# A gated cross-attention and expert block on one core: another order of the first loads

## What was changed

The first half of ctx of batch 0 is issued first on SyncE, and the first piece of x on ScalarE's queue. The vectors of the cross stage follow, then the rest of ctx of batch 0, ctx of batch 1, and the other pieces of x. The other batches of ctx come next; W_hc, W_bar and the 27 vectors are issued behind the last of them. The statistics are taken in four groups of four batches: the first at the start, and the other three behind the work of batches 0, 1 and 2. ScalarE's wait for the vectors and its tanh move behind its copies of batch 0.

```diff
+GROUPS = 4
+GROUP = B // GROUPS
...
+def over_batches_from_four(eng, step):
+    for b in range(4):
+        step(b, b % 2)
+    with eng.Fori(2, B // 2 - 1) as i:
         step(2 * i, 0)
         step(2 * i + 1, 1)
     step(B - 2, 0)
     step(B - 1, 1)
...
 # SyncE (load_ctx is split into load_ctx_low, chunks 0 to 2, and load_ctx_high, chunks 3 to 5)
-                load_x(0)
+                load_ctx_low(0, 0)
                 for dst, src in ((w1_b[:, :], w_sim[0:D].partition_broadcast(S)),
...
                     sp.dma_start(dst, src).then_inc(cross_consts_loaded, 16)
...
-                load_ctx(0, 0)
-                for g in range(1, 4):
+                load_ctx_high(0, 0)
+                load_ctx(1, 1)
+                for g in range(1, GROUPS):
                     load_x(g)
-                load_ctx(1, 1)
+
+                with sp.Fori(1, B // 2 - 1) as i:
+                    load_ctx(2 * i, 0)
+                    load_ctx(2 * i + 1, 1)
+                load_ctx(B - 2, 0)
+                load_ctx(B - 1, 1)
 
                 for dst, part in ((W_hc, 0), (W_bar, 3)):
                     sp.dma_start(dst[:, :, :], W_qv[part * D:(part + 1) * D, :].rearrange("(c p) n -> p c n", p=P)) \
...
                 assert n == N_CONSTS
-                with sp.Fori(1, B // 2 - 1) as i:
-                    load_ctx(2 * i, 0)
-                    load_ctx(2 * i + 1, 1)
-                load_ctx(B - 2, 0)
-                load_ctx(B - 1, 1)
-
                 sp.wait_ge(hq_ps, B)
...
 # GpSimd
-            for k, (first, end) in enumerate(((0, 4), (4, B))):
-                pool.wait_ge(var_done, k + 1)
+            for g in range(GROUPS):
+                first, end = GROUP * g, GROUP * (g + 1)
+                pool.wait_ge(var_done, g + 1)
                 pool.tensor_tensor(rstd[:, first:end], var_eps[:, first:end], minus_half[0:S, first:end], ALU.pow) \
                     .then_inc(rstd_done, 1)
...
 # ScalarE
-            act.wait_ge(cross_consts_loaded, N_CROSS * 16)
+            act.dma_start(x_all[:, 0:GROUP, :], x_v[:, 0:GROUP, :]).then_inc(x_loaded[0], 16)
             act.preload_act_table(ACT.Exp)
-            act.activation(tg[:, :], g_b[:, :], ACT.Tanh).then_inc(gate_done, 1)
...
             high_ctxT(0, range(JC))
             high_aT(0)
+            act.wait_ge(cross_consts_loaded, N_CROSS * 16)
+            act.activation(tg[:, :], g_b[:, :], ACT.Tanh).then_inc(gate_done, 1)
...
 # VectorE
-            first_stats(0, 4)
+            first_stats(0)
             dve.wait_ge(cross_consts_loaded, N_CROSS * 16)
             dve.wait_ge(rstd_done, 1)
...
-                if isinstance(b, int) and b == 0:
-                    first_stats(4, B)
+                if isinstance(b, int) and b < GROUPS - 1:
+                    first_stats(b + 1)
+                if isinstance(b, int) and b == GROUP - 2:
                     dve.wait_ge(rstd_done, 2)
-
-            over_batches(dve, cross)
+                if isinstance(b, int) and b == GROUP - 1:
+                    dve.wait_ge(rstd_done, GROUPS)
+
+            over_batches_from_four(dve, cross)
```

More of the change, by code:

```diff
@@ L83, in over_batches @@
     with eng.Fori(1, B // 2 - 1) as i:
+        step(2 * i, 0)
+        step(2 * i + 1, 1)
+    step(B - 2, 0)
+    step(B - 1, 1)
+def over_batches_from_four(eng, step):
+    for b in range(4):
+        step(b, b % 2)
+    with eng.Fori(2, B // 2 - 1) as i:
         step(2 * i, 0)
@@ L301, in build @@
         rank_bank = bank[1][0:S, 4 * S + E:4 * S + 3 * E]
-        x_loaded = [sem(f"x_loaded{g}") for g in range(4)]
+        x_loaded = [sem(f"x_loaded{g}") for g in range(GROUPS)]
         cross_consts_loaded = sem("cross_consts_loaded")
@@ L454, in _, with load_ctx_chunks, load_ctx_low, load_ctx_high @@
             with nc.allow_non_contiguous_dma(reason="short vectors laid over partitions"):
+                def load_ctx_chunks(b, p, first, end):
+                    sp.dma_start(ctx[p][:, first:end, :],
+                                 ctx_1024[b, first * P:end * P, :].rearrange("(c p) n -> p c n", p=P)) \
+                        .then_inc(ctx_loaded[p], 16)
+                def load_ctx_low(b, p):
+                    if not (isinstance(b, int) and b < 2):
+                        sp.wait_ge(hq_half, b - 1)
+                    load_ctx_chunks(b, p, 0, JC // 2)
+                def load_ctx_high(b, p):
+                    full = (JC - 1) * P
+                    even = JREST - JREST % 16
+                    if not (isinstance(b, int) and b < 2):
+                        sp.wait_ge(hq_ps, b - 1)
+                    load_ctx_chunks(b, p, JC // 2, JC - 1)
+                    sp.dma_start(ctx[p][0:even, JC - 1, :], ctx_1024[b, full:full + even, :]) \
+                        .then_inc(ctx_loaded[p], 16)
+                    sp.dma_start(ctx[p][even:JREST, JC - 1, :], ctx_1024[b, full + even:C, :]) \
+                        .then_inc(ctx_loaded[p], 16)
+                def load_ctx(b, p):
+                    load_ctx_low(b, p)
+                    load_ctx_high(b, p)
                 def load_x(g):
-                    sp.dma_start(x_all[:, 4 * g:4 * g + 4, :], x_v[:, 4 * g:4 * g + 4, :]).then_inc(x_loaded[g], 16)
-                load_x(0)
+                    sp.dma_start(x_all[:, GROUP * g:GROUP * (g + 1), :], x_v[:, GROUP * g:GROUP * (g + 1), :]) \
+                        .then_inc(x_loaded[g], 16)
+                load_ctx_low(0, 0)
                 for dst, src in ((w1_b[:, :], w_sim[0:D].partition_broadcast(S)),
@@ L472, in const @@
                     sp.dma_start(dst, src).then_inc(consts_loaded, 16)
[L475 to L488, removed]
-                load_ctx(0, 0)
-                for g in range(1, 4):
-                    load_x(g)
-                load_ctx(1, 1)
+                load_ctx_high(0, 0)
+                load_ctx(1, 1)
+                for g in range(1, GROUPS):
+                    load_x(g)
+                with sp.Fori(1, B // 2 - 1) as i:
[3 more added lines that the diff above has]
+                load_ctx(B - 1, 1)
                 for dst, part in ((W_hc, 0), (W_bar, 3)):
@@ L685, in _ @@
             for k, (first, end) in enumerate(((0, B // 2), (B // 2, B))):
-                pool.wait_ge(var_done, k + 3)
+                pool.wait_ge(var_done, GROUPS + k + 1)
                 pool.tensor_tensor(rstd[:, first:end], var_eps[:, first:end], minus_half[0:S, first:end], ALU.pow) \
@@ L1234, in row_stats, with first_stats @@
                 dve.tensor_scalar(var_eps[:, first:end], mv[:, first:end, 1], EPS, None, ALU.add).then_inc(var_done, 1)
[L1236 to L1239, removed]
+            def first_stats(g):
+                dve.wait_ge(x_loaded[g], 16)
+                for b in range(GROUP * g, GROUP * (g + 1)):
                     ins = dve.bn_stats(stats[:, b, :], x_all[:, b, :])
                 own(ins)
-                row_stats(first, end)
-            first_stats(0, 4)
+                row_stats(GROUP * g, GROUP * (g + 1))
+            first_stats(0)
             dve.wait_ge(cross_consts_loaded, N_CROSS * 16)
@@ L1411, in _ @@
             dve.wait_ge(y_done, B)
-            dve.wait_ge(rstd_done, 3)
+            dve.wait_ge(rstd_done, GROUPS + 1)
             next_hs(0)
@@ L1423, in _ @@
             dve.wait_ge(attb_loaded, 32)
-            dve.wait_ge(rstd_done, 4)
+            dve.wait_ge(rstd_done, GROUPS + 2)
             def softmax_shift(t, u):
```

## The computation

```python
hc  = layernorm(x)                                       # (16, 100, 512)
Sim = (hc @ w1)[:, :, None] + (ctx @ w2)[:, None, :] + einsum('bid,bjd->bij', hc * w3, ctx) + b_sim
A   = softmax(Sim, axis=2)
hq_hat = einsum('bij,bjd->bid', A, ctx)
Batt   = softmax(max(Sim, axis=2), axis=1)
hc_bar = einsum('bi,bid->bd', Batt, hc)[:, None, :]
feats  = concatenate([hc, hq_hat, hc * hq_hat, hc * hc_bar], axis=-1)
x = x + tanh(g_xattn) * (feats @ W_qv + b_qv)            # W_qv: (2048, 512)
x = x + tanh(g_ffn) * ffn(layernorm(x))                  # attention, router, top 2 of 8 experts
```

## Baseline

| | us |
|---|---|
| median of 3 runs (lowest, highest) | 1220.74 (1219.41, 1221.25) |
| the profiled execution's own time | 1220.83 |
| its span in the trace | 1219.1 |
| PE, DVE, ACT, POOL busy in the span | 1098.1, 854.9, 579.8, 261.5 |
| SyncE issues W_hc, W_bar and the 27 vectors | 24.64 to 55.07 |
| SyncE issues the bias of the projection (L516) | 277.99 |
| first matmul of the projection (L1034) | 288.58 |

### One profiled run, no edit

How to read it: one execution, slowest core, us unless ns; L and a number is a source line. 1 busy time by engine, 2 the same in 40 slices (tenths; PEclk the granted TensorE clock), 3 DMA queues, 4 the chain that set the end, 5 groups by cost and what they waited for, 6 DMA issues and landing times.

```text
span 1219.1 us, 21200 instructions
## 1 busy us (share of the span) xinstructions
PE 1098.1 (90%) x6788; PEld 903.1 (74%) x6788; DVE 854.9 (70%) x2004; ACT 579.8 (48%) x1292; POOL 261.5 (21%) x219
## 2 busy tenths in 40 slices
PE   2598999986999989999999929999999999999993
PEld 2466666654666668878888718999998998998993
DVE  3545555536999976667776548888887888888881
ACT  1233444425666634444444415564564565556550
POOL 1150000003666630222222220111111111111111
PEclk9899999997999999999999958999999999999997
DMA  7543322318993000110011457778868868778754
GB/s 188 141 165 101 97 97 97 97 49 238 381 382 112 0 12 1 28 28 27 27 27 51 121 156 255 239 227 244 250 209 249 261 196 261 235 222 252 237 141 125
DMA packets 124079, 189.77 MB, mean 156 GB/s; under 512 B 35032, under 2 KB 36284, under 8 KB 123976
## 3 DMA queue, kind: packets, MB, share of 16 engines
q1 hardware_dynamic: 113544, 170.09, 42.4%
q0 software_dynamic: 10496, 19.18, 8.4%
HBM read 137.02 MB, written 55.49 MB: 158 GB/s over the span
## 4 chain that ended last, share of the span: by engine, by line
PE 66%; DVE 12%; SPq 5%; ACT 5%; DMA 5%; issue 5%; POOL 1%; DVEq 1%; ACTq 0%; POOLq 0%
PE bank L1002 7%; PE bank L1195 6%; PE bank L1196 6%; PE bank L1197 6%; PE bank L1211 6%; PE bank L1213 6%; PE bank L1212 6%; PE bank L1087 4%; DMA ctx<-in_ctx_dram 4%; DVE Wel L1397 3%; PE bank L1161 2%; PE bank L1055 2%; PE bank L1064 2%; PE bank L1103 2%; ACT att L834 2%
## 5 line engine op out<-in xcount | busy, mean ns | idle before, releaser
L1195 PE MATMUL bank<-mTh,w1l 128*128 128x256 f32 x640 | 182.2, 285 | 4.7 <-DVE w1l L1596 4.7
L1196 PE MATMUL bank<-mTl,w1h 128*128 128x256 f32 x640 | 182.2, 285 | 0.0
L1197 PE MATMUL bank<-mTh,w1h 128*128 128x256 f32 x640 | 182.1, 285 | 0.0
L708 POOL DMA_INDIRECT total<-y_t,row_i x40 | 65.8, 1644 | 420.5 <-DVE y_t L1623 407.8
L681 POOL TENSOR_TENSOR We<-We,W_hc 128x512 f32<-128x512 f32 x64 | 100.1, 1594 | 241.6 <-ACT We L794 241.6
L904 ACT ACTIVATE w2h<-raw 128x512 fp32r<-128x512 f32 x160 | 99.4, 621 | 109.8 <-PE bank L1213 108.1
L1195 PEld LDWEIGHTS bank<-mTh,w1l 128*128 128x128 f32 x640 | 123.9, 194 | 5.8 <-issue 5.1
L1211 PE MATMUL bank<-w2h,h1l 128*128 128x512 f32 x320 | 126.4, 395 | 0.0
L1213 PE MATMUL bank<-w2h,h1h 128*128 128x512 f32 x320 | 124.7, 390 | 0.0
L1212 PE MATMUL bank<-w2l,h1h 128*128 128x512 f32 x320 | 124.5, 389 | 0.0
L1196 PEld LDWEIGHTS bank<-mTl,w1h 128*128 128x128 f32 x640 | 123.9, 194 | 0.7
(11 more groups left out here) (206 smaller groups left out, 2359.7 us busy)
## 6 DMA issues: line engine op xcount, KB each, us to landing
raw<-in_L_ffn_w_dram SPq DMA_DIRECT2D x40, 1024.0 KB, 8.0
raw<-in_L_ffn_w_dram SPq DMA_DIRECT2D x20, 2048.0 KB, 9.1
lists<-zeros SPq DMA_DIRECT2D x12, 2560.0 KB, 21.3
ctx<-in_ctx_dram SPq DMA_DIRECT2D x16, 768.0 KB
xs<-lists SPq DMA_DIRECT2D x20, 512.0 KB, 8.0
ctx<-in_ctx_dram SPq DMA_DIRECT2D x16, 512.0 KB
b_t<-in_L_ffn_b_dram SPq DMA_DIRECT2D x20, 256.0 KB, 8.3
x_all<-in_x_dram SPq DMA_DIRECT2D x4, 800.0 KB
```

Of the source, the lines that this page charges most:

```text
L1195: nc.tensor.matmul(bank[f % 2][:, 0:TR], wl, mTh[p][:, c, :], start=(c == 0), stop=False)
L1196: nc.tensor.matmul(bank[f % 2][:, 0:TR], wh, mTl[p][:, c, :], start=False, stop=False)
L1197: m = nc.tensor.matmul(bank[f % 2][:, 0:TR], wh, mTh[p][:, c, :], start=False, stop=(c == KC - 1))
```

## On the chip

| | before | after |
|---|---|---|
| median, us (lowest, highest) | 1220.51 (1219.41, 1221.25) | 1206.25 (1202.88, 1207.56) |
| the profiled execution's own time | 1220.83 | 1205.70 |
| its span in the trace | 1219.1 | 1204.0 |
| transposes of batch 2 start | 62.62 | 45.94 |
| transposes of batch 3 start | 77.60 | 60.67 |

What follows compares the result with a forecast made beforehand. The prediction took the early part to be bounded by the loads and SyncE's queue that issues them, not by an engine. Its only counted term was batch 2's earlier start: 1220.7 - 16.7 = 1204.0 us, range 1199 to 1210.

Steps and rivals of the forecast that it cites:

- Batch 0 a little earlier: At the kernel's start, all of batch 0 is there earlier; its transposes start 2.5 us before the old 18.23 us.
- Batch 1 without a wait: Scores of batch 0 end at about 30.5 us; batch 1's transposes follow at once, 7.8 us earlier than 38.30 us.
- Batch 2 asked for at once: Batch 0 ends at 40.9 us; batch 2's transposes start at 45.9 us instead of 62.6 us: 16.7 us.
- The statistics of x: The other three groups of statistics, some 3 us each, fit into waits of VectorE; no share in the sum.
- The end of the stage: About 30 us of issues behind the last ctx push the bias back by 1 to 2 us; counted as nothing.
- From there the old pace: After batch 2 starts, the rounds repeat at their old pace; the sum keeps the whole 16.7 us.

## Review

### Why the prediction was right

The prediction put the time at 1204.0 us, 16.7 us below the kernel before; measured were 1206.25 us, 14.3 us less. The main cause of the gain is that two 1 MB loads of W and 27 short vectors no longer stand in SyncE's program in front of ctx of batch 2, and with W there, it is the vectors behind it that made the queue late. With W and the vectors put back in front of batch 2, and all else as changed, the kernel took 1222.04 us beside 1222.17 us for the kernel before (ratio 1.0005), and PE stood idle for 14.04 us until batch 2 was there; with only the 2 MB of W put back it took 1205.82 us and kept the whole gain (ratio 0.9872). So the cost was time of issue and not the bytes of W. How much of it the vectors would cost without W in front of them was not tried: put in front they took 27.9 us to issue, at the end of the stage 20.3 us, and SyncE had about 21 us to spare before batch 2 was asked for (17.2 to 38.65 us).

Step by step:

- Batch 0 a little earlier. Forecast: the first transposes 2.5 us earlier, at 15.7 us; measured 16.17 us against 18.23. But two other kernels that kept the old order of loads had them at 16.51 and 16.72 us, and the four kernels with the new order at 15.48 to 16.17 us. So the 18.23 us from which the forecast was taken was the latest of three executions in the old order, the new order itself is worth somewhere from 0.3 to 2.8 us, and that the forecast came within 0.5 us is in part luck. The Trainium skill, page "DMA: Bandwidth & Descriptors", section "Issuing engines are not separate DMA queues", says that transfers started by different engines run on the same 16 DMA engines and interleave, and that only issue time is saved. This trace agrees: with the first piece of x on ScalarE's queue, VectorE could begin on that piece at 10.96 us where it began at 8.33 us before, and ctx of batch 0 was complete little earlier (16.17 us against 16.51 to 18.23).
- Batch 1 without a wait. Forecast: its transposes at 30.5 us instead of 38.30 us; measured 31.20 us. This was put down to the order of loads, and the new order is enough for it: with W and the vectors still in front of batch 2, it had batch 0's product start at 35.66 us, as in the changed kernel (35.65 us). But it is not the only way. With W and the vectors late and nothing else changed, these transposes started at 34.04 us, 4.3 us earlier than in the kernel before, and at 34.66 us with the divided statistics as well. In the kernel before, W was issued from 24.64 us on, right behind the last pieces of ctx of batch 1 (22.14 and 24.30 us), and landed 14.2 and 17.9 us after its issue, so it was on its way at the same time; that its bytes held up batch 1 there is not shown, as no run separates W from the vectors in the old order. The bytes of W were shown to be free only in the new order.
- Batch 2 asked for at once. Forecast: its transposes at 45.9 us instead of 62.6 us; measured 45.94 us against 62.62. This 16.7 us is the sum of the prediction, and it was met: batch 0 ended at 41.06 us (forecast 40.9), and batch 2 followed 4.88 us later. For that distance the prediction had read 5.5 us from a later round and then used 5.0 without a reason, so that this distance came out right is in part luck; the round before that one took 4.7 us (72.9 to 77.60 us).
- The statistics of x. The prediction had them fit into waits of VectorE, and gave their division no share of the sum. In the changed kernel they do fit, but only because they are divided. With the W loads and vectors late, the old order of loads, and the statistics of 12 batches still in one piece, VectorE was held from 41.69 to 52.44 us, the row maximum of batch 1 came at 53.63 us, and the kernel gained only 3.3 us (ratio 0.9975). With everything changed but the statistics taken at once it took 1212.03 us (ratio 0.9929), which is 5.8 us more than the changed kernel by the medians and 3.3 us by the traces. In the kernel before, this work lay in the shadow of the wait for batch 2, and it comes out of the shadow when the wait goes. The division is the second part that the full gain needs.
- The end of the stage. Forecast: about 30 us of issues behind the last ctx, which push the bias back by 1 to 2 us and cost nothing. Measured: 21.8 us of issues, from 233.70 to 255.45 us, done 7.3 us before the bias is issued. (The 8 us to VectorE's wait for the bias were 9.9 us in the kernel before, 277.99 to 287.9 us, which changes nothing.) The term was zero as forecast, the size was too large: behind the W loads the first three vectors took 3.7 us here, and 8.1 us in the kernel before, where SyncE had many megabytes queued in front of them.
- From there the old pace. This is the mis-sized term: of the 16.68 us at batch 2, 15.29 us were left at batch 15, and 15.1 us in the span. The 13 rounds between the two took 191.87 us, before 190.48 us. It is not shown that the change causes this: the last 12 rounds took 175.1 to 177.1 us in all seven kernels (175.13 with only the old order of loads put back, 175.50 before, 177.06 with W and the vectors late and nothing else, 177.14 in the changed kernel), without any tie to what was changed, and each round hangs on when a transfer of ctx lands. The further 0.8 us to the difference of the medians is within the spread of single runs (1202.88 to 1207.56 us).

The gain of the parts does not add up: W and the vectors late and nothing else gave 3.3 us, the new order with divided statistics alone nothing, and all together 14.3 us. W and the vectors late with divided statistics, in the old order of loads, gave 13.0 us by the medians (1210.99 beside 1223.95 us, ratio 0.9899). What the new order adds to that is about 2.6 us by the traces (the projection opens at 272.98 instead of 275.56 us); by the times the intervals overlap, so its size stays open. Not tried were the first piece of x on SyncE with all else as changed, and the vectors in front of batch 2 with W late.

### What to carry to other kernels

An engine that issues all loads in program order is itself a resource: count the number of transfers that stand in front of the one that the next round needs, and put the ones that nothing needs yet behind the last of the stream. Then look at what other engines did during the wait that goes away; work that was free there, such as a long run of statistics, becomes the next wait, and has to be cut into pieces that fit into the waits of several rounds. Parts of such a change can measure as little or nothing one by one and still be needed together.

### What the runs showed of the hardware

- A short vector that is laid over partitions took about half a microsecond of SyncE to issue, small as it is: in the kernel before, 16 loads of 0.1 KB took 7.52 us (median 0.42 us each), and 8 of 4 KB took 9.26 us (median 0.66 us, one of them 3.49 us). At the end of the stage in the changed kernel the same loads took 7.99 and 8.42 us, the longest 3.39 us, so a long single issue came there too; no run shows why. Issuing the two transfers of W, 1 MB each, took 4.61 us for the second with much queued ahead of it, and 0.99 us with only ctx of batch 15 ahead.
- A gap of PE can cost more than its length. After gaps of 2.30 and 2.03 us in batch 1 of the kernel in which only W and the vectors were late, the 12 matmuls of the product took 6.44 us in place of 5.40; the granted clock was 0.67 in the window of 50 to 60 us, and 1.00 in the changed kernel. These are the two levels, 1.2 and 2.4 GHz, mixed within a window.
- The same gaps do not always cost this. Ahead of the last product of the cross stage PE stood idle for 1.76 and then 0.68 us both in the changed kernel and in the one with W back in front of batch 2. In the first the granted clock was 0.66 from 255 to 260 us and four matmuls took 2.59 us; in the second it was 1.00 and the same four took 1.88 us. With it the second kernel opened the projection 2.2 us earlier (270.77 against 272.98 us); the traces do not show what decided it.
